# Laying out the transposed embeddings by slot, then row, in a recommendation tower

**Profiler page.** One profiled execution on the slowest core, in us unless ns is written; L12 is line 12 of the kernel. 1 busy time (PEld: TensorE's weight loads), 2 busy tenths in 40 slices (PEclk: granted clock), 3 DMA queues, 4 the chain that ended last, 5 costly groups with the idle time before them and its releaser, 6 DMA issues.

```text
span 419.8 us, 14492 instructions
## 1 busy us (share of the span) xinstructions
PE 341.1 (81%) x6336; PEld 319.3 (76%) x6336; DVE 201.1 (48%) x133; ACT 112.2 (27%) x296; POOL 296.8 (71%) x312
## 2 busy tenths in 40 slices
PE   1718577998994899849999399975999589999977
PEld 0707567988993899748999399975899479998866
DVE  5673287256724377043670448512692437704320
ACT  2131211342321413214233123221323141333413
POOL 6777777477777777777777777767777777777700
PEclk9969896999998699987999689995999979999989
DMA  5467321112122221222212222122212122121100
GB/s 117 153 191 186 116 61 52 47 48 63 55 61 55 61 59 56 61 55 62 57 50 67 56 59 59 52 56 55 65 52 65 50 59 61 50 61 53 53 9 2
DMA packets 16340, 27.84 MB, mean 66 GB/s; under 512 B 8096, under 2 KB 10160, under 8 KB 16272
## 3 DMA queue, kind: packets, MB, share of 16 engines
q0 software_dynamic: 9728, 19.94, 17.4%
q1 hardware_dynamic: 6512, 6.81, 5.6%
q10 hardware_dynamic: 32, 0.01, 0.0%
HBM read 26.73 MB, written 0.01 MB: 64 GB/s over the span
## 4 chain that ended last, share of the span: by engine, by line
PE 70%; issue 13%; DMA 9%; POOL 3%; DVE 2%; ACT 2%; ACTq 0%; SPq 0%; POOLq 0%
PE psT L561 24%; PE psG L603 12%; PE psH L635 10%; PE psT L573 9%; DMA raw<-tbl 9%; PE psF L648 8%; POOL rows L302 3%; PE psH L626 3%; PE psF L656 2%; PE psI L545 1%; DVE low L506 1%; PE psF L616 1%; ACT high L407 1%; DVE hot L457 1%; DMA rows<-tbl,idx 1%
## 5 line engine op out<-in xcount | busy, mean ns | idle before, releaser
L302 POOL DMA_INDIRECT rows<-tbl,idx x304 | 295.9, 973 | 100.6 <-issue 88.7
L457 DVE TENSOR_TENSOR hot<-psI,row_f 125x2048 fp32r<-125x2048 f32 (+1 forms) x56 | 130.2, 2361 | 77.9 <-PE psI L545 70.4
L480 DVE STREAM_TRANSPOSE gram<-psG 128x864 f32<-128x864 f32 (+1 forms) x32 | 42.9, 1423 | 106.0 <-PE psG L603 106.0
L561 PE MATMUL psT<-hot,high 125*128 125x256 f32 x464 | 70.3, 297 | 19.0 <-ACT xT L347 9.4
L573 PE MATMUL psT<-ident,rows 128*128 128x128 f32 x320 | 53.7, 303 | 36.3 <-issue 34.5
L561 PEld LDWEIGHTS psT<-hot,high 125*128 125x128 f32 x464 | 62.3, 200 | 21.4 <-ACT xT L347 9.5
L573 PEld LDWEIGHTS psT<-ident,rows 128*128 128x128 f32 x320 | 40.8, 156 | 40.7 <-issue 39.2
L561 PE MATMUL psT<-hot,low 125*128 125x256 f32 x464 | 67.3, 290 | 0.0
L603 PE MATMUL psG<-emb 128*32 128x27 f32 x4096 | 55.5, 196 | 9.6 <-issue 5.5
L341 ACT COPY emb<-psT 128x512 f32<-128x512 f32 x80 | 46.2, 591 | 63.9 <-PE psT L573 62.0
L561 PEld LDWEIGHTS psT<-hot,low 125*128 125x128 f32 x464 | 62.4, 200 | 0.0
(11 more groups left out here) (34 smaller groups left out, 123.0 us busy)
## 6 DMA issues: line engine op xcount, KB each, us to landing
rows<-tbl,idx POOLq DMA_INDIRECT x304, 2.5
raw<-tbl SPq DMA_DIRECT2D x6, 500.0 KB
rows<-dense SPq DMA_DIRECT2D x16, 64.0 KB
w1p<-w_pairs SPq DMA_DIRECT2D x1, 702.0 KB
raw<-tbl SPq DMA_DIRECT2D x1, 625.0 KB
w1d<-w_dense SPq DMA_DIRECT2D x1, 512.0 KB
w2s<-w SPq DMA_DIRECT2D x1, 512.0 KB
idx<-ids SPq DMA_DIRECT2D x16, 13.0 KB
```

Source lines behind the costliest of these rows:

```text
L302: pool.indirect_dma_start(out=rows[q][:, s, :], out_offset=None, in_=tables[f], in_offset=bass.IndirectOffsetOnAxis(ap=idx[q][:, f:f + 1], ...
L457: last = nc.vector.tensor_tensor(hot[g % HOTS][:, at:at + ch, :], psI[0:KR, j, :].unsqueeze(1).broadcast_to([KR, ch, 2 * P]), row_f[ch][:, ...
L480: nc.vector.transpose(dst, src).then_inc(gram_turned, 1)
L561: last = nc.tensor.matmul(psT[BANK[1, "look", g]][:, 2 * j:2 * j + 2, :], part[:, c, :], hot[g % HOTS][:, at + c, :], start=(m == 0), stop ...
```

**Timings so far.**

| | before |
|---|---|
| time of the kernel, median of 2 | 420.1 us |
| span of the profiled execution | 419.8 us |
| TensorE matmul busy | 341.1 us (81%) |
| TensorE weight load busy | 319.3 us (76%) |
| GpSimd busy | 296.8 us (71%) |
| VectorE busy | 201.1 us (48%) |
| ScalarE busy | 112.2 us (27%) |

**Reference program.**

```python
# 2048 samples, 26 fields, embeddings of 128 floats
e = jnp.stack([tbl_f[ids[:, f]] for f in range(26)], axis=1)       # (2048, 26, 128)
sd = jnp.einsum('bfd,bd->bf', e, dense)
ss = jnp.einsum('bfd,bgd->bfg', e, e)
z = concatenate([dense, sd, ss[:, iu, ju]], axis=1)                # iu, ju: triu, k=1
h = concatenate([z, dense], axis=1)                                # (2048, 607)
h = jnp.maximum(h @ W_top1 + b_top1, 0.0)                          # 512 wide
h = jnp.maximum(h @ W_top2 + b_top2, 0.0)                          # 256 wide
y = h @ W_top3                                                     # 1 wide
```

**Change tried.**

`emb` is laid out as 32 slots of 128 rows instead of 128 rows of 32 slots. The evictions and the placement write runs of 128 rows without a rearrangement, and the two operands of each pair product take one element from each slot, 512 bytes apart. Shapes, order and semaphores are the same.

```diff
-        emb = [sb(f"emb{q}", [D, P, SLOT]) for q in range(2)]
+        emb = [sb(f"emb{q}", [D, SLOT, P]) for q in range(2)]
...
-                nc.scalar.copy(emb[0][:, :, NR + ks[0]:NR + ks[-1] + 1],
-                               bank[:, 0, 0:len(ks), :].rearrange("d s b -> d b s"))
+                nc.scalar.copy(emb[0][:, NR + ks[0]:NR + ks[-1] + 1, :], bank[:, 0, 0:len(ks), :])
...
-                last = nc.scalar.copy(emb[q][:, :, slots[0]:slots[-1] + 1],
-                                      bank[:, 0:len(slots), :].rearrange("d s b -> d b s"))
+                last = nc.scalar.copy(emb[q][:, slots[0]:slots[-1] + 1, :], bank[:, 0:len(slots), :])
...
-                nc.vector.tensor_copy(emb[1][:, :, NR:NR + NP],
-                                      side[:, :, :].rearrange("d s b -> d b s")).then_inc(placed, 1)
+                nc.vector.tensor_copy(emb[1][:, NR:NR + NP, :], side[:, :, :]).then_inc(placed, 1)
...
-                nc.vector.memset(emb[q][:, :, NV:SLOT], 0.0).then_inc(pads_zeroed, 1)
+                nc.vector.memset(emb[q][:, NV:SLOT, :], 0.0).then_inc(pads_zeroed, 1)
...
-                            emb[q][:, b, :], emb[q][:, b, 0:NV], start=True, stop=True)
+                            emb[q][:, :, b], emb[q][:, 0:NV, b], start=True, stop=True)
```

**After the run.** Slower: a run takes 10.9% more time than it did.

The change makes the kernel slower: 466.4 us (median of 2 runs, 465.57 to 467.22) against 420.1 us, a ratio of 1.109 with a 95% interval of 1.102 to 1.116. The profiled execution has a span of 465.3 us.

What follows compares the result with a forecast made beforehand. The prediction took TensorE's own stream in the loop as the bound. Pair products of 53 us, slowed by a guessed 1.8, add 42 us to 420 us, evictions return less than 1 us: 462 us, range 420 to 520 us.

Steps and rivals of the forecast that it cites:

- TensorE's stream is the bound, and the products are on it: In the loop, nearly all of the chain over two steps is TensorE work, with the pair products on the path.
- ScalarE gains next to nothing: ScalarE's evictions: contiguous 375 ns against strided 383 ns, some 10 ns each; evictions return less than 1 us.
- Products by 1.8, 42 us in all: Pair products on TensorE: 53 us for eight pairs, slowed by a guessed 1.8, adds 42 us, almost all on the path.
- The wait at the loop top would not absorb longer products: TensorE's gap of some 5 us, then 2 us, atop each loop step: a loop cost that absorbs no longer products.
- The forecast's way to the other side, that overlap hides the slower reads: Pair products: overlap of four quadrants or instruction issue hides slower reads, time stays 420 us; within 2% had chance 0.25.
- The price of 16-byte lines: Strided operand reads: the skill says each access crossing to a new 16-byte line pays a penalty; no size given.

**Why the time came out as forecast, and where the steps were wrong.**

**The main cause.** The kernel went from 420.1 to 466.4 us because weight loads and moving columns of each pair product step 512 bytes through memory from the same start, and slow each other down (they collide). With only the moving columns strided the kernel took 431.9 us, with only the weights 435.2 us, with both 466.4 us. With both strided but 528 bytes a step it took 429.6 us, and with both at 512 bytes but the columns read 80 bytes further on 434.7 us. With the room of the 528-byte layout but steps of 512 bytes it was back at 464.6 us. A stretch of 128 records took 3.7 us where the streams collide, 2.2 to 2.6 us where they don't, and 1.2 to 2.0 us with contiguous operands. The collision is therefore about 32 to 37 of the 46 us; strided reading as such is the remaining 9 to 14 us (7 to 12 us beside the kernel before in the same batches of runs, 422.4 and 423.1 us). The two costs do not just add: over the whole execution the products with their gaps took 65.1 us before the change, 74.7 us with the columns alone strided, 85.5 us with the weights alone and 119.9 us with both, so 9.6 and 20.4 us apart and 54.8 us together. With the layout and the evictions alone, both operands contiguous, the time was 420.3 us.

**TensorE's stream is the bound, and the products are on it: right.** The products' share of the chain inside the loop rose from 11.9% to 30.4%. Of the other engines, GpSimd only waited longer for its indices (10.1 us in all before, 44.8 us after).

**ScalarE gains next to nothing: right.** The eviction of 128x256 went from 383 to 372 ns, and only the eight of 128x128 gained more, from 381 to 266 ns. VectorE's eight placements shortened off the path, from 1162 to 638 ns. The forecast did not see that other work of ScalarE would become slower: the relu went from 369 to 1142 ns while it ran beside the colliding reads. That did not set the end, because the relus still fit into the longer stretch of products (four of them in 3.65 us beside 3.72 us of products).

**Products by 1.8, 42 us in all: too small.** The forecast took one pair of tiles, 6.64 us, for all eight, got 53 us and added 0.8 of it. Over the whole execution the products with the gaps before them took 65.1 us, 8.1 us a pair, and 119.9 us after the change: they grew by 54.8 us, a factor of 1.84. So what was too small is the base: the pair that was taken is a quick one, and its last stretch was cut off 0.32 us before its end. That pair itself went from 6.95 to 14.61 us, a factor of 2.1. The factor of 1.8 was named a guess, taken from no row, so that it comes near 1.84 is luck.

**The wait at the loop top would not absorb longer products: wrong.** The forecast read this wait of about 6.8 us per step as a fixed cost of the loop. It occurs at five loop tops and fell at each of them, from 33.8 to 28.8 us in all; with small waits of the same kind TensorE gave back 5.7 us there (34.5 to 28.8). The layer-2 matmuls took 37.2 us instead of 39.8 us in all: sixteen of them follow each loop top, in one step 3.10 us at a granted clock of 0.58 before and 2.62 us at 0.69 after (part of them at the lower of the two levels, 1.2 and 2.4 GHz), each time right behind the idle time at the loop top. The last gathers no longer make TensorE wait (1.11 us before). So 54.8 us of longer products became 54.8 - 5.7 - 2.6 - 1.1 = 45.4 us, against 45.5 us between the two profiled spans (419.8 and 465.3 us); other differences, up to 2 us each, cancel. The forecast of 462 us came near the measured 466.4 us in part by luck, because a term of the products that was 13 us too small and a return of 9 us that was left out nearly cancel.

The transfers of instructions fit the shorter wait. At most loop tops before, two of them start in the first part of the wait; after, one starts there, and another in the last 2 us of the products ahead of it. The queue's line for 281.41 to 286.15 us before, then for 309.00 to 310.80 us (products) and 310.80 to 314.37 us (wait) after:

```profile
q8 instruction: 2, 0.03, 3.9%
...
q8 instruction: 1, 0.02, 3.2%
q8 instruction: 1, 0.02, 2.6%
```

Four of the five loop tops before have two such transfers and waits of 4.59 to 4.98 us in this part; the fifth has one, and the shortest wait, 4.29 us. All five after have one, and 3.40 to 3.64 us. Part of what the longer products gave back would then be time for instructions that now passes beside them. This is read from the two traces; no run tested it.

**The forecast's way to the other side, that overlap hides the slower reads: partly true.** With steps of 528 bytes two strided streams take 2.2 to 2.3 us a stretch, no more than columns alone at 512 bytes, so they do overlap. It is the collision that ends the overlap.

**The price of 16-byte lines.** The Trainium skill, SBUF — State Buffer, section on the DMA port swizzle, says that each access crossing to a new 16-byte line pays a penalty. The runs agree that there is one: with steps of 528 bytes the pair's stretches sum to 9.00 us against 6.95 us contiguous. The loss of this change is mostly another: 512 and 528 bytes both cross a line at each element, and the sums are 14.61 and 9.00 us. The same page, section on who interferes with whom, has TensorE's two read ports, one for moving columns and one for weights, as independent, and says that TensorE and ScalarE never wait on anyone. Here the measurement decides: the two reads slowed each other from 2.2 and 2.6 us alone to 3.7 us together, and ScalarE's relu to 1142 ns.

**What stays open.** How far apart the streams must start was tried at one distance only, 80 bytes, and only the steps 512 and 528 were tried. That ScalarE and VectorE are held up by the colliding reads follows from the runs, since their times return, to within 10%, with every form of them that does not collide; whether it is their writes or their reads that wait is not shown. The products of the four column quadrants overlap in the trace (records of 283 ns on average, one every 28.7 ns), and their rows start 128 bytes apart: whether a product's weights meet its own columns or those of its neighbours is not shown either, nor which part of the memory they share.

**What to carry to other kernels.**

When both operands of a matmul come from the same tile with a stride, price the two reads together: check whether weights and columns walk the same addresses at the same step, here 512 bytes, and try a row padded by a few elements if they do (four floats were worth 37 us here). A contiguous eviction is little gain where the strided one already costs nearly the same (383 against 375 ns) on an engine off the path, so leave the layout to the engine that bounds the kernel and reads it most often, here TensorE with 4096 records. Add up a group over the whole execution before it is scaled: one pair of tiles times eight gave 53 us here, the trace 65.1 us. A wait that looks like a fixed cost of a loop may still shrink when the work before it grows; give such an estimate a term for what may be returned.

**What was not expected of the hardware.**

- Weight loads and moving columns, both at a step of 512 bytes from the same start, took 3.7 us for 128 records; alone at that step they took 2.6 and 2.2 us.
- While they collided, engines that read and write other tiles slowed too: the relu from 369 to 1142 ns, the feature copy from 480 to 1779 ns, VectorE's comparison from 2361 to 3031 ns on average. At 528 bytes these were 369, 482 and 2362 ns.
- Contiguous products took 1.22 to 1.98 us for the same 128 records, with gaps of some 0.2 us between weight loads that nothing in the profile explains; over the whole execution such waits of the weight loads came to 14.5 us, and to 1.0 us with both operands strided.
- A longer stretch of work ahead of a loop top shortened the wait there, from 4.29 to 4.98 us to 3.40 to 3.64 us in its first part, with one transfer of instructions fewer inside it at four of the five loop tops.
